# An attention and FFN kernel: the first unit's maxima in two turns, stacks loaded in halves, a reordered tail, and another share for GpSimd

**Profiler page.** The page is one execution under the profiler, slowest core; times in us unless marked ns, Lnnn a source line. Parts: engine busy times, 40 slices in busy tenths (PEclk is TensorE's granted clock), DMA queues, the critical chain, the costliest instruction groups (busy, mean ns, idle before and its releaser), DMA issues.

```text
span 1190.9 us, 23006 instructions
## 1 busy us (share of the span) xinstructions
PE 1099.4 (92%) x7121; PEld 462.7 (39%) x7121; DVE 971.0 (82%) x3104; ACT 882.7 (74%) x2096; POOL 458.0 (38%) x666
## 2 busy tenths in 40 slices
PE   7689999999999999999999999999999999988573
PEld 4124433443344434443344333443344334323342
DVE  5787788888888888887888888888888888852797
ACT  4157778687778877787768877788868776775697
POOL 2013533335333643453433633364344442233245
PEclk8679999999999999999999999999999999999777
DMA  3544143104430343015220433024301432013276
GB/s 111 172 134 161 47 148 110 38 12 131 136 100 20 107 150 106 24 41 172 94 71 12 130 127 109 21 78 161 110 29 28 156 123 81 12 63 110 59 228 208
DMA packets 80217, 116.94 MB, mean 98 GB/s; under 512 B 21344, under 2 KB 38496, under 8 KB 80096
## 3 DMA queue, kind: packets, MB, share of 16 engines
q1 hardware_dynamic: 78896, 113.38, 30.5%
q10 hardware_dynamic: 1200, 2.10, 0.6%
HBM read 66.18 MB, written 48.48 MB: 96 GB/s over the span
## 4 chain that ended last, share of the span: by engine, by line
PE 69%; issue 8%; ACT 8%; DVE 6%; POOL 4%; DMA 2%; SPq 1%; ACTq 0%; POOLq 0%; DVEq 0%
PE ps_o L755 20%; PE ps_t L737 19%; PE ps_m L723 17%; PE ps_m L708 4%; ACT prob L933 4%; PE ps_m L691 4%; PE ps_m L686 3%; DVE masked L1113 2%; DMA qst<-max_rows 1%; ACT junk L880 1%; PE ps_m L680 1%; POOL z_rstd L1376 1%; SPq L550 1%; DVE maxes L1117 1%; DVE kst L1168 1%
## 5 line engine op out<-in xcount | busy, mean ns | idle before, releaser
L933 ACT ACTIVATE prob<-ps_t 128x512 f32<-128x512 f32 (+3 forms) x1536 | 672.4, 499 | 230.6 <-PE ps_t L737 227.7
L1113 DVE CUSTOM_DVE_ANT_0 masked<-ps_m,causal 128x128 bf16<-128x128 f32 (+3 forms) x1024 | 443.5, 485 | 63.3 <-PE ps_m L723 59.0
L737 PE MATMUL ps_t<-qst,kst 99*128 99x512 bf16 (+3 forms) x1536 | 477.4, 330 | 14.9 <-ACT prob L933 7.5
L723 PE MATMUL ps_m<-kst,qst 96*128 96x512 bf16 (+3 forms) x1536 | 449.3, 335 | 12.0 <-DMA qst<-scratch 10.5
L1117 DVE TENSOR_REDUCE maxes<-ps_m 128x1 f32<-128x512 f32 x512 | 329.3, 684 | 61.3 <-PE ps_m L723 58.7
L1409 POOL TENSOR_SCALAR_AFFINE_SELECT prob<-prob 128x512 f32<-128x512 f32 x256 | 162.9, 636 | 483.7 <-ACT prob L933 483.5
L755 PE MATMUL ps_o<-prob,vst 128*32 128x512 f32 (+3 forms) x3072 | 315.2, 497 | 4.6 <-ACT o_sb L943 2.5
L737 PEld LDWEIGHTS ps_t<-qst,kst 99*128 99x128 bf16 x1536 | 147.6, 97 | 246.3 <-ACT prob L933 162.1
L723 PEld LDWEIGHTS ps_m<-kst,qst 96*128 96x128 bf16 x1536 | 144.1, 99 | 247.2 <-DVE maxes L1113 78.5
L755 PEld LDWEIGHTS ps_o<-prob,vst 128*32 128x32 f32 x3072 | 68.1, 108 | 102.5 <-issue 64.5
L1113 DVE DVE_READ_ACCUMULATOR2_ANT maxes<- 128x1 f32 x1024 | 84.9, 83 | 0.0
(11 more groups left out here) (116 smaller groups left out, 765.3 us busy)
## 6 DMA issues: line engine op xcount, KB each, us to landing
qst<-scratch SPq DMA_DIRECT2D x192, 128.0 KB, 2.9
outputs<-o_sb SPq DMA_DIRECT2D x63, 256.0 KB, 3.1
scratch<-parts SPq DMA_DIRECT2D x15, 768.0 KB, 4.2
sT<-outputs SPq DMA_DIRECT2D x31, 256.0 KB
denom_inv<-inverses SPq DMA_DIRECT2D x31, 256.0 KB
rows<-in_L_attn_x_dram SPq DMA_DIRECT2D x7, 1024.0 KB, 8.6
sums<-xn SPq DMA_DIRECT2D x28, 256.0 KB, 2.4
qkv<-sums SPq DMA_DIRECT2D x28, 256.0 KB, 3.5
```

The costliest lines, as they stand in the source:

```text
L723: last = pe.matmul(ring[:, n * length:(n + 1) * length], qst[u // 2][0:KROWS, NKV * (u % 2) + j, qt * P:(qt + 1) * P], kst[par][0:KROWS, j ...
L737: pe.matmul(ps_t[:, i % RING, q0:CHUNK], kst[par][:, head, kt * P:(kt + 1) * P], qst[u // 2][:, NKV * (u % 2) + head, c * CHUNK + q0:(c + ...
L933: act.activation(prob[:, n % PROBS, head, q0:CHUNK], ps_t[:, i % RING, q0:CHUNK], ACT.Exp, scale=DH ** -0.5).then_inc(exped, 1)
L1113: last = dve.tensor_tensor_reduce(masked[:, i % 2, m * length:(m + 1) * length], view[:, m, :], causal[:, CHUNK - length:CHUNK], 1.0, NEG, ...
```

**Old kernel.**

| what | before |
|---|---|
| median of 3 runs | 1188.89 us (1188.86 to 1195.01) |
| profiled execution, its own time | 1193.63 us |
| its span in the profile | 1190.9 us |
| busy PE / DVE / ACT / POOL | 1099.4 / 971.0 / 882.7 / 458.0 us |
| mean granted clock of PE | 0.959 |
| first score bank on PE | 41.61 us |
| first score matmul of step 0 | 70.24 us |
| last values of the last batch | 1091.81 us |
| first FFN quantisation | 1111.36 us |

**Task.**

```python
def attn(x):                       # x: (8, 1024, 256), 16 heads of 16, 4 key/value heads
    xn = x * lax.rsqrt(jnp.mean(x * x, axis=-1, keepdims=True) + EPS) * norm_w
    q, k, v = heads(xn @ w_q), heads(xn @ w_k), heads(xn @ w_v)
    q, k = q * rf, k * rf          # a factor per position and channel
    scores = jnp.einsum('brknd,bkmd->brknm', q5, k) / scale
    p = softmax(where(causal, scores, -inf))
    return x + einsum(p, v) @ w_o

def ffn(x):
    x_scale = max(abs(x).max() / 127, EPS)         # one scale for the whole tensor
    x_int8 = clip(round(x / x_scale), -128, 127)
    return (x_int8 @ weight_int8.T) * x_scale * weight_scale.T + bias

x = layernorm(x + attn(x))
x = layernorm(x + ffn(x))
```

**Change tried.**

1. Only 21 banks come ahead of step 0. The maxima of the first four query tiles (12 banks) are complete by then; they make a turn of their own (unit number -1), whose rows are written for the first half of the queries. The other 28 banks go between steps 0, 1 and 2. After step 3, the rows for the second half of the queries are written. Both turns are written by SP (heads 0, 1) and ACT (heads 2, 3), three DMAs per head. Steps 3 to 7 take the 29 banks that steps 0 to 7 took.
2. The first key stack and the first query stack are loaded in two halves of 512 columns, with a semaphore for the first half.
3. After the last batch, a multiplication of the join on DVE and the first output projection on PE come ahead of the half that is normalised last; ten transposes of the identity are put around the last values.
4. In the FFN, POOL normalises two tiles of each batch but the last (was one), and adds the bias sum to the third pair (was DVE).

```diff
+FIRST_FULL = [qt for qt, *_ in MAX_BANKS].index(TILES // 2)
+FIRST_BANKS = 21
+FIRST_STEPS = 3
...
-    if s < MAX_STEP:
-        start, stop = 0, MAX_STEP
+    if first and n < FIRST_STEPS:
+        start, stop = 0, FIRST_STEPS
+        lo, hi = FIRST_BANKS, NMB + FIRST_LEAD
+    elif s < MAX_STEP:
+        start, stop = FIRST_STEPS if first and u == 0 else 0, MAX_STEP
         lo, hi = due - NMB + (FIRST_LEAD if first and u == 0 else LEADS[u]), due
...
+        def load_first_max(eng, u, h, landed):
+
+            t0 = 0 if u < 0 else TILES // 2
+            n = TILES // 2
+            for s in range(3):
+                dst = qst[0][KROWS + s:KROWS + s + 1, h, t0 * P:t0 * P + CHUNK].rearrange("o (t q) -> o t q", q=P)
+                at = (s * NKV + h) * TILES + t0
+                eng.dma_start(dst, max_rows[at:at + n, :]).then_inc(landed, 16)
...
-                for t, part in enumerate(Q_ORDER):
-                    src = scratch[1, heads.start * DH:heads.stop * DH, part].rearrange("(h d) n -> d h n", d=DH)
-                    sp.dma_start(qst[0][t:KROWS:NPART, heads], src).then_inc(in_, 16)
+                for c in range(2) if heads.start == 0 else (slice(0, SEQ),):
+                    cols = slice(c * CHUNK, (c + 1) * CHUNK) if heads.start == 0 else c
+                    landed = first_half_q_in if heads.start == 0 and c == 0 else in_
+                    for t, part in enumerate(Q_ORDER):
+                        src = scratch[1, heads.start * DH:heads.stop * DH, part].rearrange("(h d) n -> d h n", d=DH)
+                        sp.dma_start(qst[0][t:KROWS:NPART, heads, cols], src[:, :, cols]).then_inc(landed, 16)
             store_parts(2, 0)
             load_x([1], x1_in)
-            load_max(0, 0)
+            load_max(-1, 0)
...
+                if b == 0 and n == CHUNK // P and head == 0:
+                    pe.wait_ge(first_max_in[0], 192)
+                    pe.wait_ge(first_max_in[1], 192)
...
-            for i in range(NMB + FIRST_LEAD):
+            for i in range(FIRST_BANKS):
                 bank(0, 0, i)
-                if i == NMB + 3:
-                    wait_place("max", 0, 0)
-                    job("max", 0, 0, 0, None, ring_bank("max", 0, 0))
+                if i == FIRST_FULL + 3:
+                    wait_place("max", 0, -1)
+                    job("max", -1, 0, 0, None, ring_bank("max", 0, -1))
...
+            pe.wait_ge(bank_read, NB * UNITS * NMB)
+            turn_identity(5)
             for m in values_at(STEPS):
                 times_v(NB - 1, 1, m)
+            turn_identity(5)
...
             last.then_inc(last_full, 1)
+            job("wo", 0, b, 1, None, banks_b[0])
             pe.wait_ge(last_normal, 1)
...
-            for i in (0, 1):
-                job("wo", i, b, 1, None, banks_b[i])
+            job("wo", 1, b, 1, None, banks_b[1])
...
             act.wait_ge(first_k_out, 16)
-            for t, part in enumerate((0, 1, 2, 0, 1, 0)):
-                keys = scratch[0, 0:NKV * DH, part].rearrange("(h d) n -> d h n", d=DH)
-                act.dma_start(kst[0][t:KROWS:NPART, 0:NKV], keys).then_inc(k_in, 16)
+            for c, landed in enumerate((first_half_k_in, k_in)):
+                if c:
+                    act.wait_ge(first_out, 16)
+                cols = slice(c * CHUNK, (c + 1) * CHUNK)
+                for t, part in enumerate((0, 1, 2, 0, 1, 0)):
+                    keys = scratch[0, 0:NKV * DH, part].rearrange("(h d) n -> d h n", d=DH)
+                    act.dma_start(kst[0][t:KROWS:NPART, 0:NKV, cols], keys[:, :, cols]).then_inc(landed, 16)
             split_section(2)
...
+                        if first and n == FIRST_STEPS and head == NKV - 1:
+                            job("max", 0, 0, 0, ring_bank("max", 0, 0))
...
-                for t in (2 * i, 2 * i + 1)[:2 if i < 3 else 1]:
+                for t in (2 * i, 2 * i + 1) if i < 3 else ():
                     act.activation(z[g % 4][:, t], z[g % 4][:, t], ACT.Identity, scale=z_rstd[g % 2][:, t:t + 1],
...
             every_batch(dve, batch)
             b = NB - 1
+            dve.wait_ge(s_in, b * 128 + 96)
+            dve.tensor_tensor(sT[:, 1, 0:CHUNK], sT[:, 1, 0:CHUNK], denom_inv[:, :], ALU.mult).then_inc(joined, 1)
             dve.wait_ge(last_full, 1)
...
-                    dve.tensor_tensor(pair, pair, y_bias[:, i].rearrange("p (t n) -> p t n", t=2), ALU.add).then_inc(z_done, 1)
+                    if last or i != 2:
...
+                        dve.tensor_tensor(pair, pair, y_bias[:, i].rearrange("p (t n) -> p t n", t=2), ALU.add).then_inc(z_done, 1)
...
+                    if i == 3 and not first:
+                        last_tiles(g - 1)
+                    if i == 3 and not last:
+                        pool.wait_ge(acc_read, g * 4 + 3)
+                        pool.wait_ge(sum_in[2], 16 * g + 16)
+                        pair = z[g % 4][:, 4:6]
+                        pool.tensor_tensor(pair, pair, y_bias[:, 2].rearrange("p (t n) -> p t n", t=2), ALU.add).then_inc(z_added, 1)
...
+            def last_tiles(g):
+
+                pool.wait_ge(fln_chain, g * 3 + 3)
+                for t in (TILES - 2, TILES - 1):
+                    pool.tensor_scalar(z[g % 4][:, t], z[g % 4][:, t], z_rstd[g % 2][:, t:t + 1], z_shift[g % 2][:, t:t + 1],
+                                       ALU.mult, ALU.add).then_inc(o_pool, 1)
```

More of the change, by code:

```diff
@@ L174, in banks_at @@
         lo, hi = due, due + LEADS[(u + 1) % UNITS]
-    rooms = [room(u * UNIT_STEPS + i) for i in range(start, stop)]
+    rooms = [1 if first and n < FIRST_STEPS else room(u * UNIT_STEPS + i) for i in range(start, stop)]
     begin, end = (lo + (hi - lo) * sum(rooms[:i]) // sum(rooms) for i in (s - start, s - start + 1))
@@ L182, in jobs_of @@
 def jobs_of(b, first, last):
-    found = {}
+    found = {FIRST_STEPS - 1: ("max", 0, 0, 0)} if first else {}
     for n in range(STEPS):
@@ L195, in job_ring @@
     entries = []
-    for i in range(NMB + FIRST_LEAD):
+    for i in range(FIRST_BANKS):
         entries.append(("bank", 0, i))
-        if i == NMB + 3:
-            entries.append(("max", 0, 0))
+        if i == FIRST_FULL + 3:
+            entries.append(("max", 0, -1))
     for b in range(NB):
@@ L211, in job_ring, with turn @@
     return entries
+def turn(b, u):
+    return b * UNITS + u + 1
 ENTRIES = job_ring()
@@ L348, in attention_ffn @@
         k_in = sem("k_in")
+        first_half_k_in = sem("first_half_k_in")
+        first_half_q_in = sem("first_half_q_in")
         q_in = [sem(f"q{u}_in") for u in range(UNITS)]
@@ L356, in attention_ffn @@
         max_in = sem("max_in")
+        first_max_in = [sem(f"first_max_in{q}") for q in range(2)]
         scores = sem("scores")
@@ L406, in attention_ffn @@
         o_pool = sem("o_pool")
+        z_added = sem("z_added")
         block = ctx.enter_context(nc.Block())
@@ L428, in wait_stored, with wait_added @@
                 eng.wait_ge(parts_out, 16 * count - 16)
+        def wait_added(eng, g, i):
+            if g < NB - 1 and i == 2:
+                eng.wait_ge(z_added, g + 1)
+            else:
+                eng.wait_ge(z_done, 3 * g + ((1, 2, 0, 3)[i] if g < NB - 1 else i + 1))
         def wait_read(eng, kind, i, b):
-            eng.wait_ge(free[kind], b * NJOB[kind] + i + 1)
+            eng.wait_ge(free[kind], turn(b, i) + 1 if kind == "max" else b * NJOB[kind] + i + 1)
             if kind == "kv":
@@ L436, in wait_full @@
         def wait_full(eng, kind, i, b):
-            eng.wait_ge(full[kind], b * NJOB[kind] + i + 1)
+            eng.wait_ge(full[kind], turn(b, i) + 1 if kind == "max" else b * NJOB[kind] + i + 1)
+        def load_first_max(eng, u, h, landed):
[5 more added lines that the diff above has]
+                eng.dma_start(dst, max_rows[at:at + n, :]).then_inc(landed, 16)
         @block.sync
@@ L539, in load_sum @@
                 if g:
-                    sp.wait_ge(z_done, k - 3)
+                    wait_added(sp, g - 1, i)
                 sp.dma_start(y_bias[:, i], sums[g, :, i]).then_inc(sum_in[i], 16)
@@ L545, in load_max @@
                 wait_read(sp, "max", u, b)
+                if b == 0 and u <= 0:
+                    for h in (0, 1):
+                        load_first_max(sp, u, h, first_max_in[0])
+                    return
                 h0 = NKV * (u % 2)
@@ L576, in batch @@
                 if first:
+                    load_max(0, 0)
                     load_x(range(2, NB // 2), x_in)
@@ L628, in store_half @@
             def store_half(g, half):
-                sp.wait_ge(o_done, g * 7 + (4 if half == 0 else 6 if g == NB - 1 else 7))
+                sp.wait_ge(o_done, g * 6 + (4 if half == 0 else 6))
                 if half:
-                    sp.wait_ge(*((o_last, 2) if g == NB - 1 else (o_pool, g + 1)))
+                    sp.wait_ge(*((o_last, 2) if g == NB - 1 else (o_pool, 2 * g + 2)))
                 tiles = slice(4 * half, 4 * half + 4)
@@ L698, in job @@
```

(77 more changed lines are left out.)

**Outcome.** Run time stayed within half a per cent, up by 0.38%.

| what | before | after |
|---|---|---|
| median | 1195.5 us (1188.86 to 1200.98, 19 runs) | 1200.77 us (1194.35 to 1203.34, 19 runs) |
| ratio to before | 1 | 1.0038, 95% interval 1.0023 to 1.0054 |
| span of the profiled execution | 1190.9 us | 1198.2 us |
| first score matmul of step 0 | 70.24 us | 60.61 us |
| second output read of batch 0 | 104.36 us | 114.10 us |

The changed kernel is slower by 0.38%, about 4.5 us. The 19 runs of the kernel before have a median of 1195.5 us, not the 1188.89 us of its first three, so the times are compared by ratio and the traces by stage. Step 0 starts 9.6 us earlier than before, and yet the first batch is 9.7 us late at its second output read. An output read is ACT's copy of the finished bank of values; there are 64 of them, and they serve here as milestones.

A forecast was written before the change was run, and what follows sets the result against it. The prediction took ScalarE to bound the FFN and VectorE to carry the start. 1188.9 - 2.7 (FFN) - 1 (joined tail) + 3 (start) gave about 1188, stated as 1187.0 us, range 1180.0 to 1193.5.

The forecast's parts named there:

- The direction: Whole kernel: 1187.0 us forecast; chances 0.28 faster by over 0.5%, 0.56 within 0.5%, 0.16 slower.
- pricing the start at +3 us: Start: new waits against idle time avoided, net 3 us slower, called the least certain term.
- twelve key loads on ACT instead of six: Start: the loads come before the last section's split, ahead of VectorE's first bank, up to 2.8 us later.
- the longer write of the rows: Start, after step 3: two queues with six issues each instead of one with three, some 2 us longer.
- the bubble: Start, after step 3: no banks left to run during the write of the rows, about 3 us.
- 3 us won back: Start: idle time now avoided may give back 3 us.
- a guess: Start: idle time could be hidden better than counted, so 1187.0 us instead of about 1188.
- The bound: Start, 42 to about 92 us: VectorE idle only 5.5 us, the most that hiding four steps can win.
- Joined tail: After the last batch: first output projection and join no longer behind the normalised half; projections keep 8.08 us; 1 us gained.
- FFN: FFN: GpSimd takes a tile per batch from ACT; seven batches give back 3.4 us, counted as 2.7 us gained.

**Why the prediction was wrong.**

Two milestones serve below: step 0, the first scores of the first unit, and the second output read, ACT's second copy of a finished bank of values in the first batch. Each time at them comes from one trace per kernel; ratios are to the unchanged kernel, from 10 or 19 runs of each changed one. A bank is one piece of scores that PE multiplies and VectorE reduces to find the row maxima, and a turn is the passage of finished maxima to the rows that the scores need.

**The direction.** A gain of 0.2% was forecast (1187.0 us against 1188.89), and the change cost 0.38% (1.0023 to 1.0054): 1200.77 us, outside the range to 1193.5. Part of that distance is no effect of the change, since the unchanged kernel itself has a median of 1195.5 us over 19 runs and had 1188.89 in three. The sign is an effect of the change.

**The main cause: two waits for the rows of the maxima, with too little left to run beside them.** The change splits the first unit's maxima in two turns, and each turn ends in a chain (split, transposition, copy, DMA) before PE may go on. PE stands idle for them 7.69 us at 53 us and 6.00 us at 79 us, and DVE 8.70 and 5.77 us; before, PE waited 0.98 us, since ten banks of the next unit were left to run. With these row DMAs, their issues and their waits taken out, the second output read came at 102.43 us instead of 114.10, and the kernel measured 0.9926 of before (0.9896 to 0.9955) instead of 1.0038. With the two turns alone undone it came at 104.93 us, against 104.36 before. So the two turns cost 9.2 us at the start. The row DMAs and waits cost 11.7 us, more than the whole of it; the interleaving of banks and steps gives 2.5 us back.

**The step that failed: pricing the start at +3 us.** It measured +9.74 us. My own terms for it were 2.8 us for twelve key loads on ACT instead of six, 2 us for the longer write of the rows, 3 us for the bubble and 3 us won back; they add up to +4.8 and not to the +3 I wrote, and +4.8 would have put the sum at 1190.0, still inside my range. From the sum of about 1188 to the 1187.0 I went on a guess. Term by term:

- The bound was right: VectorE had only 5.5 us of idle time to give, so little could be won by hiding four steps. The change did the opposite, and VectorE's idle time rose to 15.5 us with its busy time unchanged (44.5 and 44.3 us).
- The first turn's wait is missing from the sum. I gave the longer write, 2 us more, and the lack of banks, about 3 us, to the second turn only. But the first is the worse one: 10.10 us from the copy of the rows to step 0, where nine banks were there to cover it and lasted to 54.6 us. The same chain had taken 3.46 us, and I gave it no wait at all here.
- Why 10 us: six DMAs on each of two queues take 4.4 and 4.8 us to issue where three took 1.85, and they land beside a 1 MB load of the next batch's rows that had been issued 1.1 us before them. With three DMAs and the load still ahead, landing took 6.6 us and step 0 came at 60.91 us; with the load alone moved behind the twelve, at 59.61; with three DMAs and the load behind them, landing took 2.3 us, step 0 came at 55.08, the second output read at 106.44 and the ratio was 0.9994 (0.9974 to 1.0014). Read singly, the first two runs would acquit both suspects.
- The 3 us to be won back from idle time are there, but buried under the waits. The interleaving itself was sound: DVE is busy 14.34 of 14.5 us from 64 to 78.5, and without the row DMAs the second output read comes 2.5 us ahead of the kernel with the turns undone (102.43 and 104.93 us).
- The 2.8 us for twelve key loads did not come. ACT's split did start 2.5 us later (38.64 us, 36.17 before), but VectorE had been idle for 2.51 us at just that place, waiting for the first queries; its first bank is at 41.90 us in one trace and 42.02 in the other. A delay must be held against the wait that follows it.

**Joined tail: right in sign, too small.** Forecast 1 us, measured 2.5 us (19.06 to 16.56 us). I kept the 32 projections at their 8.08 us. They took 7.24 us, at a granted clock of 1.00 where it had been 0.87, and eight of them no longer stood behind the normalised half. In all six traces of kernels with the new tail the projections took 7.23 or 7.24 us and the stage 16.56 to 16.58 us, so the gain repeats; for the old tail there is one trace. How much of it is due to the added transposes and how much to the order is open: no run took them apart.

**FFN: right.** Forecast 2.7 us, measured 2.1 us (79.54 to 77.41 us). ACT set the period, and it fell from 8.44 to 8.04 us, 0.40 us for the tile of 0.49 that GpSimd took over; the trace shows no wait of VectorE for GpSimd's sum. From the first quantisation to the last norm constants that came at this regular period (1166.34 us before, 1173.32 after) this made 2.45 us. The end of the FFN gives 0.32 us of it back: from those constants on it is 24.88 us, where it was 24.56. GpSimd there comes from its two tiles and sum straight into three bias additions and the next constants without a pause; that this is the reason was not tested.

**Two rules on DMAs, held against the first wait.** The Trainium skill's page "DMA: Bandwidth & Descriptors", in its section "Issuing engines are not separate DMA queues", says that DMAs issued by different engines run on the same 16 DMA engines and interleave there. The runs agree: with the load moved behind the twelve, small DMAs issued by ACT up to 56.15 us, beside a 1 MB load that SP issued at 55.09 us, let step 0 start only at 59.61 us, so that a second issuing engine bought no way around the load. The Trainium skill's same page adds, in its section "Queues, rings and completion order", that a DMA's completion mark lands only after every earlier write of that DMA engine; this fits a landing of 6.6 us behind the load against 2.3 us ahead of it, though no run here separates that from plain sharing of bandwidth.

**What to carry to other kernels.**

Splitting one hand-over (compute, then DMA, then continue) into two to start the consumer sooner pays its latency twice: count, for each of the two, the work that is left to run from the last input to the first output, and compare it with the latency that the trace shows for the hand-over, here 3.4 us at its best and 10.10 us beside other transfers. When a small transfer is on the critical path, look at both how many issues it takes and what big transfer was issued just before it on any queue; change both together, since either alone may show nothing. Where an engine is the bound, first read how much idle time it has in the stretch (5.5 us here): that is all that any overlap can win.

**What the runs showed of the hardware.**

PE's granted clock in the mixed stretch (banks, scores and values in turn). The first three windows are of the changed kernel, on both sides of its second wait (78.5 to 84.49 us); the last, behind the dots, is of the kernel without the row DMAs, which has no such wait:

```profile
70.00:78.50 8.50, 6.21 (x33) 1.82 (x31) 8.34 (x37) 3.02 (x12) 2.14 (x6) 0.98 0.00 0
78.00:78.50 0.50, 0.40 (x2) 0.15 (x1) 0.50 (x5) 0.00 (x0) 0.00 (x0) 0.61 0.00 0
86.00:88.00 2.00, 2.00 (x6) 0.71 (x5) 1.64 (x5) 1.74 (x5) 0.00 (x0) 0.50 1.04 350
...
72.00:74.00 2.00, 2.00 (x6) 0.79 (x6) 2.00 (x7) 1.77 (x5) 0.00 (x0) 0.50 0.29 47
```

PE had reached 1.00 (2.4 GHz) at 68 us, 9 us earlier than in the kernel before (about 77 us). It fell to 0.50 (1.2 GHz) at about 78.2 us, while PE still had work and ahead of the wait; in the 8.5 us up to 78.5 PE had been busy 6.21 us; most of its waits there were for VectorE to free a bank. The kernel without the row DMAs fell in the same way at about 71.1 us, without a wait for rows, after PE had been busy 1.12 us of the 2 us from 68 to 70. So the fall is not the work of the second wait; how long it would have lasted without the wait is open. In the changed kernel the clock was at 0.50 until about 88.4 us, 3.9 us beyond the wait, and a 512-column matmul took 0.43 us from start to start there, where the kernel before had 0.22 us at 1.00 (79.54 to 79.76 us); VectorE, fed at that pace, was busy 1.64 us in a window of 2. In the kernel without the row DMAs it was at 0.50 from 71.1 to about 77.9 us.

The unchanged code of the attention part shows stretches at a lower granted clock in one execution and none at that place in another (0.83 from 552 to 562 us before, 1.00 from 552 to 572 us after). Ten to 25 runs of one kernel spread by 6 to 15 us, for this reason or others. A difference of half a per cent was read from milestones in the traces, not from a span.
